# Last attention: score maxima reduced in pairs from four PSUM banks, exponentials on two, the split of the maxima on GpSimd

## The diff under test

The reductions take two banks in one instruction (at every odd slot), from four banks 0 to 3; the exponentials have two banks, 4 and 5. `maxed` counts pairs, and a maximum matmul waits for the pair two before its own. VectorE's `fold` keeps only the copy from PSUM; the four operations that split the maxima run on GpSimd, ahead of its other work of the half batch.

```diff
--- before.py
+++ after.py
@@ -1337,7 +1337,7 @@
             sp.wait_ge(self.fin_out[i], 16 * NB // 2)
 
     def gpsimd(self, g):
-        rot, part, m4 = self.rot, self.part, self.m4
+        rot, part, m4, mt, mp = self.rot, self.part, self.m4, self.mt, self.mp
         g.step(g.e.memset(self.VA[:, :, :], 0.0))
         g.settle()
         for j in range(2):
@@ -1359,6 +1359,19 @@
             if b < NB:
                 g.wait_ge(self.part1, 2 * b + s + 1)
                 g.e.tensor_tensor(part[:, 2, :], rot[:, 1, :], part[:, 1, :], ALU.subtract).then_inc(self.rested, 1)
+
+        def fold(b, half):
+
+            if b < NB:
+                g.wait_ge(self.mt_put, 2 * b + half + 1)
+                g.wait_ge(self.mx_out[1 - half], 16 * (b + half))
+                g.step(g.e.tensor_copy(mp[:, 0, :], mt[:, :]))
+                g.settle()
+                g.step(g.e.tensor_tensor(mt[:, :], mt[:, :], mp[:, 0, :], ALU.subtract))
+                g.settle()
+                g.step(g.e.tensor_copy(mp[:, 1, :], mt[:, :]))
+                g.settle()
+                g.e.tensor_tensor(mp[:, 2, :], mt[:, :], mp[:, 1, :], ALU.subtract).then_inc(self.mp_put, 1)
 
         def rope(src):
             for n, (par, tab) in enumerate(((0, 0), (1, 1), (0, 1), (1, 0))):
@@ -1404,7 +1417,9 @@
             heads(1, s)
             first_part(1, s)
             other_parts(1, s)
+        fold(0, 0)
         for b in range(NB + 1):
+            fold(b, 1)
             heads(b + 2, 0)
             first_part(b + 2, 0)
             other_parts(b + 2, 0)
@@ -1414,6 +1429,7 @@
             heads(b + 2, 1)
             first_part(b + 2, 1)
             other_parts(b + 2, 1)
+            fold(b + 1, 0)
             values(b + 1)
 
     def tensor(self, pe):
@@ -1447,23 +1463,23 @@
             k, h, qt, at = b % 3, u // 4, u % 4, 64 * b + u
             self.stacked(pe, b)
             pe.wait_ge(self.ones_put, 48)
-            pe.wait_ge(self.maxed, at - 2)
-            pe.e.matmul(ps[:, at % 3, :], QS[0:KR, k, h, 128 * qt:128 * qt + 128], KS[0:KR, k, h, :],
+            pe.wait_ge(self.maxed, at // 2 - 1)
+            pe.e.matmul(ps[:, at % 4, :], QS[0:KR, k, h, 128 * qt:128 * qt + 128], KS[0:KR, k, h, :],
                         start=True, stop=True).then_inc(self.seen, 1)
 
         def fold(b, half):
             if b >= NB:
                 return
             bank_six(self.mt_put, 2 * b + half + 1)
-            pe.wait_ge(self.maxed, 64 * b + 32 * half + 32)
+            pe.wait_ge(self.maxed, 32 * b + 16 * half + 16)
             pe.e.transpose(ps[0:32, 6, 0:128], self.mx[:, b % 2, 32 * half:32 * half + 32], ident).then_inc(self.foldt, 1)
 
         def weigh(b, key, n, j):
             k, q, kt = b % 3, key // 2, 2 * (key % 2) + n
             h, at = 4 * q + j, 64 * b + 8 * key + 4 * n + j
             pe.wait_ge(self.mx_back[q // 2], 16 * (b + 1))
-            pe.wait_ge(self.exp, at - 2)
-            pe.e.matmul(ps[:, 3 + at % 3, :], KS[0:KR, k, h, 128 * kt:128 * kt + 128], QS[0:KR, k, h, :],
+            pe.wait_ge(self.exp, at - 1)
+            pe.e.matmul(ps[:, 4 + at % 2, :], KS[0:KR, k, h, 128 * kt:128 * kt + 128], QS[0:KR, k, h, :],
                         start=True, stop=True).then_inc(self.weighed, 1)
 
         def apply(b, key, n):
@@ -1578,7 +1594,7 @@
             at = 64 * b + 8 * key + 4 * n + j
             a.wait_ge(self.weighed, at + 1)
             a.wait_ge(self.pv, 8 * b + key - 1)
-            a.e.activation(self.PT[:, key % 2, j, n, :], ps[:, 3 + at % 3, :], ACT.Exp,
+            a.e.activation(self.PT[:, key % 2, j, n, :], ps[:, 4 + at % 2, :], ACT.Exp,
                            scale=1.0 / math.sqrt(8.0)).then_inc(self.exp, 1)
 
         def gathered(b, q):
@@ -1627,7 +1643,7 @@
                     gathered((8 * b + key - 1) // 8, (8 * b + key - 1) % 8 // 2)
 
     def vector(self, v):
-        ps, mx, mt, mp = self.k.ps, self.mx, self.mt, self.mp
+        ps, mx, mt = self.k.ps, self.mx, self.mt
 
         def blank(j):
             v.e.memset(self.KS[64:self.KR, j, :, :], 0.0).then_inc(self.blanked, 1)
@@ -1649,11 +1665,12 @@
                                   ALU.add).then_inc(self.vb_put, 1)
 
         def maximum(b, u):
-            if b < NB:
+
+            if b < NB and u % 2:
                 at = 64 * b + u
                 v.wait_ge(self.seen, at + 1)
                 v.wait_ge(self.foldt, 2 * b - 3 + u // 32)
-                v.e.tensor_reduce(mx[:, b % 2, u:u + 1], ps[:, at % 3, :], AX, ALU.max,
+                v.e.tensor_reduce(mx[:, b % 2, u - 1:u + 1], ps[:, at % 4 - 1:at % 4 + 1, :], AX, ALU.max,
                                   negate=True).then_inc(self.maxed, 1)
 
         def fold(b, half):
@@ -1662,15 +1679,6 @@
                 v.wait_ge(self.foldt, f + 1)
                 v.wait_ge(self.mp_put, f)
                 v.e.tensor_copy(mt[:, :], ps[0:32, 6, 0:128]).then_inc(self.mt_put, 1)
-                v.wait_ge(self.mt_put, f + 1)
-                v.wait_ge(self.mx_out[1 - half], 16 * (b + half))
-                v.step(v.e.tensor_copy(mp[:, 0, :], mt[:, :]))
-                v.settle()
-                v.step(v.e.tensor_tensor(mt[:, :], mt[:, :], mp[:, 0, :], ALU.subtract))
-                v.settle()
-                v.step(v.e.tensor_copy(mp[:, 1, :], mt[:, :]))
-                v.settle()
-                v.e.tensor_tensor(mp[:, 2, :], mt[:, :], mp[:, 1, :], ALU.subtract).then_inc(self.mp_put, 1)
 
         def divide(b, q):
             v.wait_ge(self.oe_read, 5 * b + q + 1)
```

## The program it belongs to

```python
q = apply_rope(proj(Wq, bq), rope)
k = apply_rope(proj(Wk, bk), rope)
v = apply_rope(proj(Wv, bv), rope)
scores = jnp.einsum('bhqd,bhkd->bhqk', q, k) / math.sqrt(hd)
probs = jax.nn.softmax(scores, axis=-1)
out = jnp.einsum('bhqk,bhkd->bhqd', probs, v)
out = apply_rope(out, -rope)
out = out.transpose(0, 2, 1, 3).reshape(B, N, DIM)
return out @ Wo.T + bo
```

## Baseline

| | |
|---|---|
| median of 3 runs | 3321.2 us (3319.03 to 3331.09) |
| profiled execution | 3333.74 us, span 3331.9 us |
| TensorE matmuls (PE) busy | 2953.2 us, 89% of the span |
| VectorE (DVE) busy | 2474.0 us, 74% |
| ScalarE (ACT) busy | 1777.8 us, 53% |
| GpSimd (POOL) busy | 1247.2 us, 37% |
| first and last reduction of the stage begin | 2389.2 and 3272.3 us |
| mean granted TensorE clock | 0.933 of full speed |

### One profiled run, no edit

The page is one execution under the profiler, slowest core; times in us unless marked ns, Lnnn a source line. Parts: engine busy times, 40 slices in busy tenths (PEclk is TensorE's granted clock), DMA queues, the critical chain, the costliest instruction groups (busy, mean ns, idle before and its releaser), DMA issues.

```text
span 3331.9 us, 55546 instructions
## 1 busy us (share of the span) xinstructions
PE 2953.2 (89%) x20718; PEld 1618.8 (49%) x20844; DVE 2474.0 (74%) x5263; ACT 1777.8 (53%) x4719; POOL 1247.2 (37%) x1131
## 2 busy tenths in 40 slices
PE   4997899999797799999888499999399999999998
PEld 3994466666543366666533266666123333333332
DVE  8323889898486898989487666663598888888883
ACT  3112566666422466666522466664056766666676
POOL 0001888888200788888300111110213232323221
PEclk8557999999898899999999799999589999999999
DMA  5411111111100011111100211100334343333320
GB/s 142 99 37 70 23 24 30 29 25 34 30 1 20 12 27 31 24 35 24 35 7 1 60 39 39 39 26 12 102 95 122 84 117 89 112 94 108 98 79 15
DMA packets 166443, 173.60 MB, mean 52 GB/s; under 512 B 22619, under 2 KB 153989, under 8 KB 161669
## 3 DMA queue, kind: packets, MB, share of 16 engines
q1 hardware_dynamic: 159774, 166.86, 18.7%
q10 hardware_dynamic: 6400, 3.18, 0.4%
HBM read 85.34 MB, written 55.31 MB: 42 GB/s over the span
## 4 chain that ended last, share of the span: by engine, by line
PE 69%; DVE 19%; ACT 7%; issue 3%; DMA 2%; SPq 1%; POOL 0%; POOLq 0%; ACTq 0%; DVEq 0%
PE ps L1476 7%; PE ps L1451 6%; PE ps L475 6%; PE ps L1466 6%; PE ps L104 5%; PE ps L512 4%; PE ps L263 3%; PE ps L502 3%; PE ps L761 3%; ACT l_pm L556 3%; PE ps L767 2%; PE ps L773 2%; PE ps L487 2%; DVE h_mx L1656 2%; PE ps L534 2%
## 5 line engine op out<-in xcount | busy, mean ns | idle before, releaser
L1656 DVE TENSOR_REDUCE h_mx<-ps 128x1 f32<-128x512 f32 x1024 | 646.6, 682 | 76.1 <-PE ps L1451 75.8
L1581 ACT ACTIVATE h_pt<-ps 128x512 f32<-128x512 f32 x1024 | 549.7, 601 | 225.9 <-PE ps L1466 220.5
L556 ACT ACTIVATE l_pm<-ps,l_nmx 128x128 f32<-128x128 f32 x1024 | 366.9, 384 | 242.2 <-DVE l_nmx L631 242.2
L1451 PE MATMUL ps<-h_ks,h_qs 96*128 96x512 bf16 x1024 | 399.2, 392 | 37.9 <-DMA h_ks<-in_ones 24.1
L1466 PE MATMUL ps<-h_qs,h_ks 96*128 96x512 bf16 x1024 | 388.8, 384 | 6.1 <-ACT h_pt L1581 5.8
L475 PE MATMUL ps<-l_wq,R 128*128 128x512 f32 x512 | 267.6, 648 | 94.9 <-DVE l_t L622 43.2
L461 POOL TENSOR_TENSOR l_t<-l_t 128x1024 f32<-128x1024 f32 x128 | 302.1, 2360 | 53.3 <-DVE l_t L622 53.3
L429 POOL TENSOR_TENSOR l_pm<-l_pm,l_rc 128x1024 f32<-128x1024 f32 x128 | 242.9, 1898 | 199.8 <-DVE l_rc L661 199.8
L1476 PE MATMUL ps<-h_pt,h_va 128*32 128x512 f32 x2048 | 274.2, 608 | 0.0
L454 POOL TENSOR_TENSOR l_t<-l_t,l_inv 128x1024 f32<-128x1024 f32 x128 | 243.8, 1904 | 0.0
L1466 PEld LDWEIGHTS ps<-h_qs,h_ks 96*128 96x128 bf16 x1024 | 98.9, 98 | 284.6 <-ACT h_pt L1581 174.7
(11 more groups left out here) (214 smaller groups left out, 6214.8 us busy)
## 6 DMA issues: line engine op xcount, KB each, us to landing
qk_scratch<-h_part SPq DMA_DIRECT2D x96, 384.0 KB, 3.5
h_qs<-qk_scratch SPq DMA_DIRECT2D x16, 1152.0 KB
h_ks<-qk_scratch SPq DMA_DIRECT2D x16, 1152.0 KB
c_w<-in_taps SPq DMA_DIRECT2D x32, 512.0 KB, 5.4
l_vs<-l_vt SPq DMA_DIRECT2D x32, 512.0 KB, 5.7
l_vs<-l_vt SPq DMA_DIRECT2D x32, 384.0 KB, 3.7
a_xin<-in_x SPq DMA_DIRECT2D x16, 256.0 KB, 6.1
s_scratch<-m_s SPq DMA_DIRECT2D x16, 256.0 KB, 2.0
```

The costliest lines, as they stand in the source:

```text
L556: ins = a.e.activation(self.PM[:, k, w8, :], ps[:, 4 + half, 128 * (w8 % 4):128 * (w8 % 4) + 128], ACT.Exp, bias=self.nmx[:, k, w8:w8 + 1] ...
L1451: pe.e.matmul(ps[:, at % 3, :], QS[0:KR, k, h, 128 * qt:128 * qt + 128], KS[0:KR, k, h, :], start=True, stop=True).then_inc(self.seen, 1)
L1581: a.e.activation(self.PT[:, key % 2, j, n, :], ps[:, 3 + at % 3, :], ACT.Exp, scale=1.0 / math.sqrt(8.0)).then_inc(self.exp, 1)
L1656: v.e.tensor_reduce(mx[:, b % 2, u:u + 1], ps[:, at % 3, :], AX, ALU.max, negate=True).then_inc(self.maxed, 1)
```

## On the chip

The edit cost 1.1% of the run time.

The kernel after takes 3361.46 us, median of 4 runs (3355.75 to 3361.85), against 3322.27 us before (3319.03 to 3331.09): a ratio of 1.011, 95% interval 1.0087 to 1.0132. That is inside the predicted range and on the predicted side, but the forecast, 3340 us or 18.8 us over the median of before then known (3321.2), was about half of it.

The account below looks back on a forecast made before the run. The prediction took TensorE's instruction stream to bound the stage. Its terms, -27 + 44 + 5 - 3, gave +19 us: 3340 us, range 3295 to 3380, with chances faster 0.25, same 0.30, slower 0.45.

Parts of the forecast that it names:

- The cost: Third and fourth weighing matmuls wait for exponentials in two banks: 44 us over 15 batches, about 5 more in the last.
- exposed group: A group of four slots without other TensorE work to hide the wait for exponentials: 0.31 us lost in each.
- the last batch: The final batch, which has exponentials but no maxima: predicted to lose about 5 us more.
- the gain: TensorE's waits for maxima removed: 2.5 us a batch, most of it going, 37 us over 15 batches, counted as 27.
- the 27: Us counted as gained from removed waits for maxima, out of 37 over 15 batches, because new stalls overlap them.
- the first batch of maxima: The first maxima, a term separate from the 15 batches: predicted to gain 3 us.
- a paired reduction: VectorE's reduction over two banks: should cost no more than two single ones at 0.63 us each.
- the open condition of the prediction: Splits moved to GpSimd cost nothing if they end before ScalarE's slot for the store.

## Afterwards

### Why the direction was right and the size half of what came

**The cause of the loss, shown.** The change makes the kernel 39.2 us slower (3361.46 against 3322.27 us) because only two PSUM banks are left for the exponentials. The third weighing matmul of each group of four must wait until the exponential of the first has left its bank: 0.42 us from the matmul to the start of the exponential, 0.60 us of exponential, 0.06 us back to TensorE, 1.08 us in all, where TensorE has 0.86 to 0.88 us of work. A group of four slots then takes 3.10 us, where an undisturbed one of before takes 2.83. Taking the exponentials to two banks and changing nothing else cost 42.2 us (ratio 1.0118, 1.0092 to 1.0145), and when each exponential was cut to 256 columns (0.38 us), the whole change cost nothing (3313.89 us against 3319.02 us for the old kernel cut likewise). The Trainium skill (Perfetto Trace Analysis, Optimization Strategy) says that the same gap repeating on the engine that should be saturated can mean too little SBUF or PSUM for the next tile. The trace agrees: in 600 us, waits for an exponential at the third and fourth matmul of a group went from 36 (169 groups) to 267 (164 groups).

**The cost was sized well.** The prediction counted 0.31 us for each exposed group, 44 us over 15 batches, and 5 us in the last batch, 49 in all. Two banks cost 42.2 us in the old kernel, and 51.1 us where the splitting operations had already left VectorE (3360.66 against 3309.58 us). An exposed group lost 0.27 us. The last batch, which has no maxima to hide behind, lost 7.0 us, two more than forecast: there a group goes from 2.40 to 2.88 us, as the starts in the timelines show, before and after:

```profile
3294.10 0.82 PE L1466 MATMUL ps<-h_qs,h_ks 96*128 96x512 bf16 x3
...
3296.50 0.82 PE L1466 MATMUL ps<-h_qs,h_ks 96*128 96x512 bf16 x3
```

```profile
3303.01 0.61 PE L1482 MATMUL ps<-h_qs,h_ks 96*128 96x512 bf16 x2
...
3305.89 0.60 PE L1482 MATMUL ps<-h_qs,h_ks 96*128 96x512 bf16 x2
```

**The step that failed is the gain.** The prediction took the idle time of weight loads that wait for the maxima, 39.7 us in 600 of the old kernel, less the ordinary gaps, as lost time: 26 us, 37 over the run. It took 27 of them off the bill, since the new stalls would overlap them in part. Next to nothing of the 27 came, for two reasons.

First, the price was too high, because a weight load that stands idle need not delay the next matmul. Of the 119 waits of the old kernel in those 600 us, 51, of 0.20 us each, stand in groups that take 2.83 us all the same. By the starts of the weighing matmuls only three groups of a batch without other TensorE work were held up by VectorE; they took 2.92, 3.44 and 3.10 us (medians). That is 0.97 us a batch over 2.83, some 15 us over 15 batches and not 37.

Second, the new stalls overlap nearly all of that. With two banks for the exponentials and nothing else changed, the same three groups took 3.09, 3.23 and 3.10 us, no more in sum than before: while TensorE waits for an exponential, VectorE catches up, and it waits for TensorE 69.9 us in 600 instead of 50.2. The waits for maxima fell from 39.7 us (119 waits) to 4.9 us (17 waits) without anything being done about them. So hardly anything was left for the other two parts of the change to remove: pairs and split together brought the loss from 42.2 us to 39.2. These 3 us are within the noise, and most of them (2.7 in the profiled executions) lie in the first batch of maxima, which the prediction had booked apart. With nothing in the place of the 27, its own other terms give 44 + 5 - 3 = +46 us, against the 39.2 measured. The rest is, as far as the noise lets one tell, again the overlap: the two banks cost the old kernel 42.2 us and not 49, since groups that were held up already lost nothing more.

**The relief of VectorE is real with three banks, and only in part what it seems.** Moving the four splitting operations to GpSimd, with nothing else changed, made the kernel 16.2 us faster (0.9949, 0.993 to 0.9968), though TensorE's waits for maxima only went from 39.7 to 34.2 us in 600. In the profiled executions the 15 batches took 17.7 us less. Of these, 8.3 us come from one group of each batch, which VectorE had held up and which fell from 3.44 to 2.87 us. Some 6 us are a single event: with the split on VectorE one store of the maxima took 9.1 us to land (the median is 1.4), and ScalarE waited 3.9 us for it, TensorE 3.5. Behind this pause of TensorE the granted clock was 0.50 of full speed (1.2 GHz) from 3153.8 to 3160 us, after 1.00 ahead of it. The three profiled kernels with the split on VectorE show one such store; in the four with it on GpSimd the slowest took 3.1 us. Why it lands so late is open. With two exponential banks the split brought the loss from 42.2 to 34.9 us; the intervals overlap, and in the traces 4.9 of the 7.2 us gained in the 15 batches are that store. The prediction had this part folded into the one gain and did not ask what it was worth by itself.

**The pairs.** The prediction took a paired reduction to cost no more than two single ones at 0.63 us each; it lasts 1.22 us, so that held, and VectorE's busy time from 2600 to 3200 us falls from 485.5 us (two banks and split, single reductions) to 462.1 us with the pairs. It was work off an engine that hardly held anyone up: the waits for maxima were 3.0 us without the pairs and 3.3 us with them, and the times, +34.9 and +39.2 us, have overlapping intervals. The traces show one place where the pairs cost: the first group of a batch takes 4.66 us with them and 4.39 without, about 4 us over the run, for there TensorE waits 0.27 us longer for VectorE to read a head projection, which comes behind a reduction of 1.23 us. The first batch of maxima, where VectorE alone sets the pace, gained 2.7 us, as forecast (3); with the split but single reductions it had gained 1.5 of them.

**GpSimd came in time.** That the split could end too late for ScalarE's store was the open condition of the prediction. The kernel with the split alone is faster, so it does not.

**Left open.** With short exponentials the change gained only 5.1 us, less than the 16.2 us of the split alone in the old kernel with whole exponentials. The profiled executions show where it loses again against the old kernel cut likewise: the last batch takes 41.4 us instead of 38.1, and in an ordinary batch three groups take 0.13 to 0.27 us longer, which eats up what two groups that VectorE had held up gain (0.10 and 0.51 us). The round trip is there just as long as the work beside it. A version with pairs and three exponential banks was not tried, since eight banks do not hold it.

### What to carry to other kernels

Before taking a buffer from a ring, add up its round trip (producer's start to consumer's start, the consumer's time, the way back) and set it against the producer's work until it needs the slot again: here 1.08 against 0.86 us decided the case, and 0.27 us a group became 1.2% of the program. Price a wait by what it moves, not by its idle time: compare the starts of groups with and without it, here 0.97 us a batch where the idle time said 2.5. Two stalls in one beat do not add, in cost or in gain: a wait that one part of a change removes may already be swallowed by a wait that another part creates, so price the gain on the new beat, not on the old one. Try the parts alone: here one of three was worth 16 us, and another cost 42.

### What the runs showed of the hardware

An exponential out of PSUM took 0.597 us over 512 columns and 0.384 us over 256, so (597 - 384)/256 = 0.83 ns a column and 0.17 us that do not depend on the width; halving the width halves the time only in part. The Trainium skill (ScalarE: Activation LUTs, Rules for kernel authors) gives about 0.83 ns per element, and the runs agree.

A reduction over two banks took 1.22 us where two single ones, back to back, took 1.24 to 1.29 us: one instruction in place of two saved next to nothing of the time. A single one alone took 0.68 us, so (1221 - 682)/512 = 1.05 ns an element and 0.14 us that do not depend on the width. The four splitting operations over 32x128 elements took 279, 418, 279 and 417 ns on GpSimd (sum 1393) and 399, 279, 214 and 280 ns on VectorE (sum 1172).
